# The first-place ring tiles of a chunk moved ahead of the transposes of y, on three engines

## The edit

On each of three engines the work of chunk c-1's transposed y moves from ahead of the first-place ring tiles to behind them. On TensorE the transposes now follow the first-place tiles (and the rows gathered in that place), on ScalarE `y_high` follows the copies of those tiles, and on VectorE `y_low` follows the `mix` rows, the fills and the convolution of the first place. Nothing else changes.

```diff
@@ ScalarE
             for c in range(LAST_STEP):
                 b, j = c // CH + 1, c % CH
-                if 0 <= c - 1 < NC:
-                    y_high(c - 1)
                 if c == 0:
                     for q in range(HALVES):
                         high_parts(1, q)
                 taken(slots(c, 1))
+                if 0 <= c - 1 < NC:
+                    y_high(c - 1)
                 if c + 2 < NC:
                     segment_exp(c + 2, 0)
@@ VectorE
                 if c < NC:
                     y_sum(c)
                     next_state(c)
-                if 0 <= c - 1 < NC:
-                    y_low(c - 1)
                 if beyond and j == 3:
                     for t in range(2):
                         mixed_rows(b + 1, t)
...
                 if ahead and j < 2:
                     convolve(b, 3 * j)
+                if 0 <= c - 1 < NC:
+                    y_low(c - 1)
                 if c + 1 < NC:
                     chunk_rows(c + 1)
@@ TensorE
                 if c < NC:
                     chunk_back(c)
-                if 0 <= c - 1 < NC:
-                    y_transposed(c - 1)
                 for slot in slots(c, 1):
                     ring(slot)
                 own_rows(OWN_ROWS.get((c, 1), []))
+                if 0 <= c - 1 < NC:
+                    y_transposed(c - 1)
                 if c + 1 < NC:
                     chunk_front(c + 1)
```

## What the kernel has to compute

```python
xn = _layernorm(x)
zxbcdt = xn @ W_in.T                       # z (512), xBC (640), dt (8)
xBC = silu(conv_b + causal_conv4(xBC))     # x (8 heads x 64), B (64), C (64)
y = chunked_ssd(x, dt, A, B, C) + x * D    # the scan over the tokens
y = y * silu(z)
y = y * rsqrt(mean(y * y) + EPS) * norm_w
x = x + y @ W_out.T + einsum('btd,rde->bte', xn, factors) / sqrt(8)
xn = _layernorm(x)
# then attention and a mixture of experts on xn (the second phase)
```

## Where the time went without the edit

| | before |
|---|---|
| median of 3 runs | 520.33 us (519.52 to 523.62) |
| the profiled execution's own time | 515.28 us |
| span of its slowest core (core 5) | 513.6 us (cores: 507.7 to 513.6) |
| granted TensorE clock, core 5 | 0.924 |
| busy: TensorE, its weight loads | 449.0 us (87%), 329.1 us (64%) |
| busy: VectorE, ScalarE, GpSimd | 339.4 (66%), 241.6 (47%), 226.0 us (44%) |
| transposes of y on TensorE (L1275) | 64, from 101.6 to 326.9 us |

### Profiler output for the unedited kernel

How to read it: one execution, slowest core, us unless ns; L and a number is a source line. 1 busy time by engine, 2 the same in 40 slices (tenths; PEclk the granted TensorE clock), 3 DMA queues, 4 the chain that set the end, 5 groups by cost and what they waited for, 6 DMA issues and landing times. The chain is left out here.

```text
span 513.6 us, 9030 instructions; the slowest of 8 cores (507.7 to 513.6 us)
## 1 busy us (share of the span) xinstructions
PE 449.0 (87%) x3146; PEld 329.1 (64%) x3146; DVE 339.4 (66%) x720; ACT 241.6 (47%) x588; POOL 226.0 (44%) x269
## 2 busy tenths in 40 slices
PE   0868297899899889989798988999999999999996
PEld 0746075676676667666576757866667777677774
DVE  3686745769656788687877767435876666666543
ACT  1228313254823347634477434332545555556653
POOL 5207611149324356644557766313324444544430
PEclk9987758979957999999998979997999999999998
DMA  6900000000000000000000000003211222222100
GB/s 174 334 8 14 1 1 1 0 0 2 1 0 1 2 0 1 0 3 1 1 1 0 3 0 1 1 0 114 63 33 36 68 84 64 80 70 69 33 2 22
DMA packets 8782, 16.54 MB, mean 32 GB/s; under 512 B 2081, under 2 KB 5026, under 8 KB 8482
## 3 DMA queue, kind: packets, MB, share of 16 engines
q1 hardware_dynamic: 7728, 15.93, 9.9%
q10 hardware_dynamic: 1010, 0.03, 0.1%
HBM read 15.70 MB, written 0.26 MB: 31 GB/s over the span
## 5 line engine op out<-in xcount | busy, mean ns | idle before, releaser
L1882 DVE TENSOR_REDUCE part_max<-psum 128x1 f32<-128x512 f32 (+1 forms) x80 | 49.3, 633 | 31.0 <-PE psum L1610 23.3
L1772 ACT ACTIVATE probs<-psum 128x512 f32<-128x512 f32 (+1 forms) x80 | 44.3, 554 | 47.6 <-PE psum L1635 27.4
L1545 POOL TENSOR_TENSOR ex_lo<-ex_raw,ex_hi 128x768 fp32r<-128x768 f32 x22 | 41.1, 1869 | 46.9 <-ACT ex_hi L1744 46.9
L860 DVE SCALAR_TENSOR_TENSOR conv<-psum,conv_w,conv 128x511 f32<-128x511 f32 (+2 forms) x60 | 44.6, 747 | 17.2 <-ACT conv L652 15.8
L502 POOL TENSOR_TENSOR scan<-scan,decay 128x512 f32<-128x512 f32 x16 | 30.5, 1904 | 51.3 <-DVE scan L936 51.3
L104 PE MATMUL psum<-stage 128*128 128x512 f32 (+1 forms) x80 | 38.0, 475 | 13.4 <-DVE conv L860 9.9
L1264 PEld LDWEIGHTS psum<-scan 128*128 128x128 f32 x256 | 36.1, 218 | 8.8 <-issue 8.8
L512 POOL TENSOR_TENSOR yv<-yv,scan 128x512 f32<-128x512 f32 x16 | 20.4, 1273 | 37.0 <-DVE scan L955 36.8
L1264 PE MATMUL psum<-scan 128*128 128x64 f32 x256 | 35.2, 298 | 0.0
L714 ACT ACTIVATE yT_hi<-psum 128x512 fp32r<-128x512 f32 x16 | 9.5, 595 | 54.4 <-PE psum L1275 54.4
L1649 PE MATMUL psum<-probs,values 128*32 128x128 f32 (+3 forms) x768 | 35.0, 256 | 0.0
(11 more groups left out here) (299 smaller groups left out, 1327.9 us busy)
## 6 DMA issues: line engine op xcount, KB each, us to landing
ex_raw<-in_experts SPq DMA_DIRECT2D x22, 384.0 KB, 3.1
x<-in_u SPq DMA_DIRECT2D x4, 512.0 KB, 13.3
zs<-in_factors SPq DMA_DIRECT2D x1, 1024.0 KB, 6.8
xc<-in_factors SPq DMA_DIRECT2D x1, 1024.0 KB, 7.0
xc<-in_w_xbc SPq DMA_DIRECT2D x1, 640.0 KB, 11.2
zs<-in_w_zdt SPq DMA_DIRECT2D x1, 520.0 KB, 8.2
k_parts<-in_w_out SPq DMA_DIRECT2D x1, 512.0 KB, 8.6
k_parts<-in_w_own SPq DMA_DIRECT2D x1, 274.0 KB, 5.3
```

The lines of the kernel that those rows point to most:

```text
L860: nc.vector.scalar_tensor_tensor(conv[:, n, back:], bank[:, 0:BLK - back], conv_w[:, n, w:w + 1], conv[:, n, back:], ALU.mult, ALU.add).th ...
L1545: nc.gpsimd.tensor_tensor(w_lo[:, e % WRING, :], w_raw[:, e % RAWS, :], w_hi[:, e % WRING, :].bitcast(F32), ALU.subtract).then_inc(w_lo_re ...
L1772: nc.scalar.activation(probs[:, n % PRING, 0:w], psum[:, B_S + n % 2, 0:w], ACT.Exp, scale=float(DH) ** -0.5).then_inc(prob_ready, 1)
L1882: nc.vector.tensor_reduce(part_max[:, p % 2, sp % SPH, first // BANK:first // BANK + 1], psum[:, MAX_BANKS[u], 0:w], AX, ALU.max).then_inc ...
```

## Forecast, written ahead of the run

TensorE was taken to set the pace in the chunk loop (matmuls busy 66.41 of 73.0 us in four steps), so only its idle time could change. 3.7 us lost less 3.5 won gave +0.2 us: 520.6 us, range 516.5 to 525.0.

## Timing with the edit

The edit cost 1.1% of the run time.

| | before | after |
|---|---|---|
| median of 20 runs | 520.73 us (513.0 to 523.64) | 524.32 us (521.2 to 526.96) |
| ratio to before, 95% interval | | 1.0112 [1.0086, 1.0138] |
| span of the slowest core in the profiled execution | 513.6 us | 522.5 us |
| median span of each die's cores | 511.9, 511.1 us | 518.8, 518.1 us |
| granted TensorE clock, median of each die's cores | 0.935, 0.937 | 0.922, 0.923 |

The kernel is slower by 1.1%, about 5.8 us by the ratio. All cores share in it: in the profiled execution the fastest of them (516.7 us) is slower than the slowest was before (513.6 us). The time is that of the slowest core. The average core took 518.6 us over the 20 executions, against 510.3 us over 14 executions of the kernel before that ran beside the experiments.

What follows compares the result with a forecast made beforehand.

Steps and rivals of the forecast that it cites:

- the outcome that had been given a chance of 0.13: Whole kernel: the forecast's outcome "slower", chance 0.13, beside within 1% at 0.77 and faster by over 1% at 0.10.
- Won, 3.5 us: Chunk loop, TensorE's waits for VectorE: 2.5 us from transposes of y and 1 us from earlier convolutions would go.
- the transposes' wait for VectorE would be filled (2.5 us): Transposes of y wait 5.1 us in 5 places for VectorE's bank reading; ring work there would save 2.5 us.
- earlier convolutions would bring 1 us: Steps with j = 0: VectorE's convolution starts about 1 us earlier, saving 0.5 us in each of two steps.
- Lost by direct waits, 3.7 us: Steps with j = 2, z product first: about 1.5 us lost in steps 2 and 6, about 0.7 in step 10.
- VectorE reach the next chunk's rows 1.6 us late: Step shown with j = 2: VectorE free near 195.6 instead of 193.98, after z copies, y_high and y_low.
- The chain that it named: After VectorE's delay, weights, skip, z_silu and third z copy shift; TensorE's next-block transposes already wait for a z copy.
- chunks 11 to 14 stay as they are: Late chunk loop: chunks 11 to 14 have no first-place tiles, so no change was expected there.
- the clock (0.75 in one step, 1.00 in others) adds noise in both directions: TensorE's clock in the chunk loop: expected to add noise both ways, with no size put in the sum.

## Review

### Why the prediction was wrong

The forecast was no change, 520.6 us, as a balance of 3.5 us won and 3.7 us lost. The kernel became slower by 1.12% (524.32 us). That lies inside the stated range of 516.5 to 525.0 us, but near its end, and in the outcome that had been given a chance of 0.13. That the range held it is no credit to the mechanism: the term that made the difference was not in the sum.

**The main cause.** In the steps whose first-place ring tile is a z product, VectorE's list has y_low ahead of the next chunk's rows. With the transposes and ScalarE's y_high behind the z product, VectorE stands idle for 2.51 us in front of y_low (0.54 before). For the last 0.88 us of them the rows' inputs are there, and with y_low itself that puts the rows 1.4 us later in the step. Moving only this one VectorE instruction behind the chunk's weights, with all else as changed, took the kernel from 524.32 to 513.29 us (11.0 us, or 9.9 by the ratios 1.0112 and 0.9921), ratio 0.9921 [0.9877, 0.9965] to the kernel before. Undoing the change for those steps alone gave 515.06 us. The Trainium skill, "TensorE: Matmul & The Clock Gate", section "Architectural detail: the array is 16× 32×32, not 1× 128×128", states that VectorE takes its instructions strictly in order; this trace agrees, with those 0.88 us of idle time ahead of work that was ready.

**Won, 3.5 us: right in kind, its size uncertain.** The forecast said that the transposes' wait for VectorE would be filled (2.5 us) and that earlier convolutions would bring 1 us. With the old order put back in the z product's steps alone, the kernel was 0.47% faster than before, 2.4 us with an interval of 0.3 to 4.6; by the average core it was 0.3 us (510.0 against 510.3). The two terms were not measured apart. At full clock steps 1, 4, 5, 8 and 9 became shorter by 0.4, 0.5, 0.5, 1.1 and 0.4 us, 2.9 us together. That part of the filled waits comes back was also right: TensorE reaches the end of steps 5 and 9 earlier and waits there 2.29 us for VectorE's convolution, where it waited 1.69.

**Lost by direct waits, 3.7 us: right in mechanism, a little large.** The forecast had VectorE reach the next chunk's rows 1.6 us late; it was 1.4 us (7.68 against 6.29 us into step 6). The chain that it named, from there by z_silu and the third z copy to the next block's transposes, is in the trace: their wait is 1.32 us, before 0.65. With matmuls that nobody reads put into the waits, which held the clock up, step 6 took 17.03 us against 15.77, step 10 14.14 against 13.54, step 11 12.36 against 11.69, and in the changed kernel step 2 took about 0.4 us more: 2.9 us. The forecast had 1.5 us each for steps 2 and 6 and 0.7 for step 10, so it was far too high for step 2. It also held that chunks 11 to 14 stay as they are, and there it was wrong: step 11 pays because ScalarE's silu copies come late (the front of chunk 12 waits 2.78 us, before 2.11).

**The step that failed: "the clock (0.75 in one step, 1.00 in others) adds noise in both directions".** The forecast treated the clock as noise; it was a cost with a sign. The waits that the change lengthened were not priced for what the clock does behind them. After the 1.32 us wait near the end of step 6 the granted clock fell from the full 2.4 GHz to 1.2 GHz for part of the time, and step 7 took 17.34 us at 0.85 instead of 15.00 at 1.00. With the 2.78 us wait in step 11 that step took 15.40 us at 0.78; with the wait filled by matmuls that nobody reads it was 12.36 us at 1.00. Part of that comes back: on six of the eight cores step 12 then took 10.08 us, against 10.96 with the wait filled (on the other two the half clock ran on, and it took 14.9 us at 0.66). Where no other drop comes in, half clock thus costs 0.4 us in step 6 (17.44 - 17.03), 2.3 in step 7 and 2.2 in steps 11 and 12, together 4.9 us. With the 2.9 us of direct waits that makes 7.8 us, against 9.3 us between the medians of the kernels with and without the z product's new place, or 8.3 by their ratios. Less the 2.4 us won it leaves 5.4 us, against the 5.8 us measured. Without the clock, 2.9 us lost and 2.4 us won would have come close to the forecast's +0.2 us.

The Trainium skill, "TensorE: Matmul & The Clock Gate", section "HAM oscillation — how this bites in real kernels", tells of a kernel in which TensorE's clock halves again after each wait for a transfer. The trace here agrees in kind, with waits for VectorE and ScalarE in place of transfers.

**What stays open.** Filling the waits behind the z product removed the half clock that they bring, on six of eight cores in step 7 and on all in step 11, but that kernel's time was not better (525.6 us, 4 runs), since the slowest core counts: two cores fell to half clock at other waits in its profiled execution, and in the other three executions four to seven cores took over 511 us. Why some cores fall in steps 3, 4 and 10 and others, with the same instructions, do not, no run here settles. In step 10 six of the eight cores fell in the changed kernel and three with the old order for the z product, though the wait ahead is 2.3 us in both; this is not in the sum above. That the clock's share is 4.9 us therefore rests on the steps' lengths, not on a timed kernel; that the loss comes from VectorE's y_low rests on a timed one.

### What to carry to other kernels

When work is moved behind something else on one engine, follow the in-order list of every engine that reads its result: what stands behind the reader there is delayed too, even if it has nothing to do with the moved work. Here it paid to move the reader itself further back. Where TensorE is nearly full, price a longer wait not at its length alone but with the granted clock of the stretch behind it, and look at all cores: the time is that of the core with the most drops.

### What the runs showed of the hardware

- Waits of 1.3 to 2.8 us on TensorE, in steps in which it was over 80% busy, went with stretches at half clock that began in them or right behind them, but not on every core: seven of eight cores dropped at the 2.29 us wait at the end of step 5, and none did when that wait was filled down to 0.4 us with 17 bf16 matmuls of 256 columns. With the old order for the z product, three of eight dropped at the same wait in step 9.
- Those matmuls took about 0.11 us each (17 of them shortened the wait by 1.88 us) and did not lengthen step 5 (17.72 us with and without them at full clock): matmuls whose result nobody reads kept the clock up here.
- Cores with the same instructions differed by 18.5 us in one execution (506.5 and 525.0 us), at mean clocks of 0.948 and 0.913.
